# One expert's whole block copied by VectorE, and the value copies moved one slot earlier

### What does this kernel compute?

```python
def ffn(x, W1, b1, W2, b2, Wr, br):          # E = 8 experts, D = 128, F = 512
    logits = x @ Wr + br
    idx = argmax(logits); gates = softmax(logits)[idx]
    for ei in range(8):
        h = gelu(xf @ W1[ei] + b1[ei])
        y = h @ W2[ei] + b2[ei]
        out = out + y * (gf * (idxf == ei))[:, None]
def attn(x, ...):                            # 16 heads of 8, latent of 32, 8 x 256 rows
    lat = layernorm(x @ W_dkv) * ln_gamma + ln_beta
    q, k, v = rope(x @ W_q), rope(lat @ W_uk), lat @ W_uv
    return softmax(causal(q @ k.T / sqrt(8))) @ v @ W_o
x = x + attn(xn) + ffn(xn)                   # xn = layernorm(x); all float32
```

### Which lines change?

W1, b1, b2 and W2 of an expert now lie side by side in one input, so one copy of 1,156 columns (before: 644) brings a slot all its weights. TensorE's `second_half` reads W2 from that copy at a fixed address and reads no expert number. The weights are loaded by three transfers in place of one for W2 and two for the rest. ScalarE copies the values in the slot that makes their products, one slot earlier than before.

```diff
-W1W = F + FC + D
+WB2 = F + FC
+WW2 = WB2 + D
+WW = WW2 + FC * D
...
-        w1 = [sb(f"w1_{i}", [P, W1W]) for i in range(3)]
-        w2 = sb("w2", [P, E * FC * D])
+        w_of = [sb(f"w_of{i}", [P, WW]) for i in range(3)]
...
-            sp.dma_start(w2[:, :].rearrange("p (e c n) -> p e c n", e=E, c=FC),
-                         W2.rearrange("e (c p) n -> p e c n", p=P)).then_inc(s_w2, 16)
             sp.dma_start(w_o[:, :, :], W_o).then_inc(s_wo, 16)
...
-            load_w1(0, E // 2)
+            load_w(0, 3)
+            load_w(3, 6)
             sp.wait_ge(s_xn, TILES - TILES // 4)
             sp.wait_ge(s_xna, TILES // 4)
-            load_w1(E // 2, E)
+            load_w(6, E)
...
-                if 0 <= t - 12 < CHUNKS:
-                    c = t - 12
+                if 0 <= t - 11 < CHUNKS:
+                    c = t - 11
                     act.wait_ge(v_done, c + 1)
                     nc.scalar.activation(v_all[:, 4 * c:4 * c + 4, :].rearrange("p j d -> p (j d)"), p_v[:, :],
                                          ACT.Copy).then_inc(s_vc, 1)
...
-            def copy_w1(t):
+            def copy_w(t):
                 e = nc.vector.value_load(expert[0:1, t:t + 1], min_val=0, max_val=E - 1)
                 if t >= 3:
                     dve.wait_ge(y_copied, t - 2)
-                v.tensor_copy(w1[t % 3][:, :], w1_all[:, bass.ds(e * W1W, W1W)]).then_inc(w1_copied, 1)
+                v.tensor_copy(w_of[t % 3][:, :], w_all[:, bass.ds(e * WW, WW)]).then_inc(w_copied, 1)
...
             def second_half(t):
-                e = nc.tensor.value_load(expert[0:1, t:t + 1], min_val=0, max_val=E - 1)
                 pe.wait_ge(gelu_done, t + 1)
                 if t > 0:
                     pe.wait_ge(y_copied, t)
                 for c in range(FC):
-                    ins = mm(p_y[:, 0:D], hidT[t % 2][:, c * P:(c + 1) * P], w2[:, bass.ds(e * (FC * D) + c * D, D)],
+                    ins = mm(p_y[:, 0:D], hidT[t % 2][:, c * P:(c + 1) * P], w_of[t % 3][:, WW2 + c * D:WW2 + (c + 1) * D],
                              start=(c == 0), stop=(c == FC - 1))
                 ins.then_inc(y_done, 1)
```

More of the change, by code:

```diff
@@ L45, with layer_program @@
 NEG = -1.0e30
-def layer_program(nc, x, w_first, w_second, W_o, W1b, W2, ones, out):
+def layer_program(nc, x, w_first, w_second, W_o, W_e, ones, out):
     ctx = ExitStack()
@@ L55, in sem @@
             return ctx.enter_context(nc.semaphore(name))
-        w1_all = sb("w1_all", [P, E * W1W])
-        x_sb = w1_all[:, E * W1W - TILES * D:E * W1W].rearrange("p (j d) -> p j d", d=D)
+        w_all = sb("w_all", [P, E * WW])
+        x_sb = w_all[:, E * WW - TILES * D:E * WW].rearrange("p (j d) -> p j d", d=D)
         w_in = sb("w_in", [P, LOW + 2 * D])
@@ L183, in layer_program @@
         s_wo = sem("s_wo")
-        w1_loaded = sem("w1_loaded")
-        w1_copied = sem("w1_copied")
+        w_loaded = sem("w_loaded")
+        w_copied = sem("w_copied")
         s_again = sem("s_again")
-        s_w2 = sem("s_w2")
         s_ones = sem("s_ones")
@@ L320, in _, with load_w @@
                 sp.dma_start(stk[64 * c + ROWS:64 * c + SH, 1, :, :], ones).then_inc(s_ones, 16)
-            sp.dma_start(w2[:, :].rearrange("p (e c n) -> p e c n", e=E, c=FC),
-                         W2.rearrange("e (c p) n -> p e c n", p=P)).then_inc(s_w2, 16)
             sp.dma_start(w_o[:, :, :], W_o).then_inc(s_wo, 16)
-            def load_w1(lo, hi):
-                sp.dma_start(w1_all[:, lo * W1W:hi * W1W].rearrange("p (e f) -> p e f", f=W1W),
-                             W1b[lo:hi].rearrange("e p f -> p e f")).then_inc(w1_loaded, 16)
-            load_w1(0, E // 2)
+            def load_w(lo, hi):
+                sp.dma_start(w_all[:, lo * WW:hi * WW].rearrange("p (e f) -> p e f", f=WW),
+                             W_e[lo:hi].rearrange("e p f -> p e f")).then_inc(w_loaded, 16)
+            load_w(0, 3)
+            load_w(3, 6)
             sp.wait_ge(s_xn, TILES - TILES // 4)
             sp.wait_ge(s_xna, TILES // 4)
-            load_w1(E // 2, E)
+            load_w(6, E)
             def store_y(i):
@@ L573, in gelu_tile @@
                     ins = nc.scalar.activation(hidT[t % 2][:, c * P:(c + 1) * P], p_pre[t % 2][:, c * P:(c + 1) * P], ACT.Gelu,
-                                               bias=w1[t % 3][:, F + c:F + c + 1])
+                                               bias=w_of[t % 3][:, F + c:F + c + 1])
                 ins.then_inc(gelu_done, 1)
@@ L764, in copy_w1 @@
                     dve.wait_ge(y_copied, t - 2)
-                v.tensor_copy(w1[t % 3][:, :], w1_all[:, bass.ds(e * W1W, W1W)]).then_inc(w1_copied, 1)
+                v.tensor_copy(w_of[t % 3][:, :], w_all[:, bass.ds(e * WW, WW)]).then_inc(w_copied, 1)
             dve.wait_ge(s_expert, 1)
-            dve.wait_ge(w1_loaded, 32)
+            dve.wait_ge(w_loaded, 48)
             for t in range(3):
-                copy_w1(t)
+                copy_w(t)
             polish_root(s_latroot, 1, 6, slice(0, TILES))
@@ L827, in finish_y @@
                     dve.wait_ge(y_stored[i % 3], 16 * (i // 3))
-                v.tensor_tensor(y_sb[i % 3][:, odd, :], p_y[:, 0:D], w1[t % 3][:, F + FC:W1W], ALU.add).then_inc(y_copied, 1)
+                v.tensor_tensor(y_sb[i % 3][:, odd, :], p_y[:, 0:D], w_of[t % 3][:, WB2:WW2], ALU.add).then_inc(y_copied, 1)
             turn(0, 0)
@@ L853, in _ @@
                 if t + 3 < SLOT_TILES:
-                    copy_w1(t + 3)
+                    copy_w(t + 3)
             dve.wait_ge(s_lexp, 1)
@@ L1104, in first_half @@
             def first_half(t):
-                pe.wait_ge(w1_copied, t + 1)
+                pe.wait_ge(w_copied, t + 1)
                 pe.wait_ge(xsT_copied, t + 1)
@@ L1109, in first_half @@
                 for c in range(FC):
-                    ins = mm(p_pre[t % 2][:, c * P:(c + 1) * P], w1[t % 3][:, c * P:(c + 1) * P], xsT[t % 2][:, :],
+                    ins = mm(p_pre[t % 2][:, c * P:(c + 1) * P], w_of[t % 3][:, c * P:(c + 1) * P], xsT[t % 2][:, :],
                              start=True, stop=True)
@@ L1129, in _ @@
             key_products(0)
-            pe.wait_ge(s_w2, 16)
             for t in range(SLOT_TILES):
@@ L1189, in _ @@
             project(attn_last, to=p_last)
-_IN = ["x", "w_first", "w_second", "W_o", "W1b", "W2", "ones"]
+_IN = ["x", "w_first", "w_second", "W_o", "W_e", "ones"]
 def kernel(L0_attn_x, L0_attn_W_q, L0_attn_W_dkv, L0_attn_W_uk, L0_attn_W_uv, L0_attn_W_o, L0_attn_ln_gamma,
@@ L1228 @@
     b2 = np.broadcast_to(np.asarray(L0_ffn_b2)[:, None, :], (E, P, D))
-    W1b = np.concatenate([np.asarray(L0_ffn_W1), b1, b2], axis=2)
-    values = [L0_attn_x, w_first.astype(f32), w_second.astype(f32), w_out.reshape(P, 2, D), W1b, L0_ffn_W2,
+    W2 = np.asarray(L0_ffn_W2).reshape(E, FC, P, D).transpose(0, 2, 1, 3).reshape(E, P, FC * D)
+    W_e = np.concatenate([np.asarray(L0_ffn_W1), b1, b2, W2], axis=2)
+    values = [L0_attn_x, w_first.astype(f32), w_second.astype(f32), w_out.reshape(P, 2, D), W_e,
               np.ones((2, SLOTS, B * S), mybir.dt.np(BF16))]
```

### What does the profiler show before the change?

One profiled execution on the slowest core, in us unless ns is written; L12 is line 12 of the kernel. 1 busy time (PEld: TensorE's weight loads), 2 busy tenths in 40 slices (PEclk: granted clock), 3 DMA queues, 4 the chain that ended last, 5 costly groups with the idle time before them and its releaser, 6 DMA issues.

```text
span 248.6 us, 5011 instructions
## 1 busy us (share of the span) xinstructions
PE 196.3 (79%) x1760; PEld 128.2 (52%) x1760; DVE 148.2 (60%) x359; ACT 112.9 (45%) x227; POOL 102.2 (41%) x175
## 2 busy tenths in 40 slices
PE   0489145879697977775988869999999999996964
PEld 0386124667475666663967634444545545453543
DVE  3845788086646684112345485769888878871063
ACT  2430103464625455022344454866584756667510
POOL 6000517643324242101000025777776768688540
PEclk9999855799959999777699997999999999998665
DMA  7999401210555434425000015001020111112201
GB/s 214 257 249 335 192 0 42 57 42 11 149 182 171 128 101 135 166 75 133 25 21 26 22 46 171 16 19 46 20 58 24 50 36 40 38 38 56 66 6 42
DMA packets 20079, 21.79 MB, mean 88 GB/s; under 512 B 3620, under 2 KB 13220, under 8 KB 20052
## 3 DMA queue, kind: packets, MB, share of 16 engines
q1 hardware_dynamic: 15672, 17.35, 23.1%
q0 software_dynamic: 1248, 2.56, 4.4%
q10 hardware_dynamic: 3136, 1.57, 2.2%
HBM read 11.21 MB, written 3.72 MB: 60 GB/s over the span
## 4 chain that ended last, share of the span: by engine, by line
PE 57%; POOL 11%; ACT 11%; DVE 9%; issue 6%; DMA 2%; POOLq 0%; DVEq 0%
PE bank L1120 11%; PE wide L1110 9%; POOL probs_all L475 8%; ACT probs_all L633 6%; PE bank L1079 6%; PE bank L987 5%; PE bank L934 4%; PE bank L942 3%; ACT xn L573 3%; PE bank L1088 3%; PE bank L927 3%; POOL xn L467 3%; PE bank L998 3%; PE bank L983 2%; PE bank L1010 2%
## 5 line engine op out<-in xcount | busy, mean ns | idle before, releaser
L633 ACT ACTIVATE probs_all<-wide 128x1536 f32<-128x1536 f32 x32 | 46.4, 1451 | 33.7 <-PE wide L1019 31.5
L475 POOL TENSOR_SCALAR_AFFINE_SELECT probs_all<-probs_all 128x512 f32<-128x512 f32 x64 | 39.8, 646 | 46.3 <-ACT probs_all L633 45.5
L463 POOL DMA_INDIRECT xs<-xn_dram,token x23 | 27.6, 1198 | 56.6 <-PE wide L1102 46.6
L808 DVE TENSOR_REDUCE mx<-bank 128x2 f32<-128x512 f32 x64 | 41.1, 684 | 11.8 <-PE bank L998 11.3
L573 ACT ACTIVATE xn<-wide,w 128x128 f32<-128x128 f32 x92 | 26.3, 369 | 22.6 <-PE wide L1110 22.6
L1079 PE MATMUL bank<-probs_all,v_all_pads 128*32 128x128 f32 (+1 forms) x512 | 30.0, 355 | 5.9 <-POOL probs_all L475 5.3
L828 DVE TENSOR_TENSOR xn<-bank,w 128x128 f32<-128x128 f32 x23 | 6.7, 289 | 46.9 <-PE bank L1120 46.9
L1120 PE MATMUL bank<-w,xn 128*128 x184 | 30.5, 317 | 4.8 <-issue 2.4
L1110 PE MATMUL wide<-xsT,w 128*128 128x128 f32 x184 | 28.6, 305 | 6.9 <-issue 3.5
L1120 PEld LDWEIGHTS bank<-w,xn 128*128 128x128 f32 x184 | 26.7, 221 | 12.0 <-issue 12.0
L1110 PEld LDWEIGHTS wide<-xsT,w 128*128 128x128 f32 x184 | 26.5, 221 | 8.0 <-issue 4.0
(11 more groups left out here) (148 smaller groups left out, 267.8 us busy)
## 6 DMA issues: line engine op xcount, KB each, us to landing
stk<-part_early SPq DMA_DIRECT2D x24, 128.0 KB
stk<-probs_all SPq DMA_DIRECT2D x24, 128.0 KB
w_all<-in_W1b SPq DMA_DIRECT2D x2, 1288.0 KB, 9.8
ys_dram<-xn SPq DMA_DIRECT2D x11, 128.0 KB, 1.8
xn_dram<-xn ACTq DMA_DIRECT2D x2, 512.0 KB, 10.5
out_rows<-low SPq DMA_DIRECT2D x8, 128.0 KB, 1.9
rot<-inv_dram SPq DMA_DIRECT2D x28, 32.0 KB
w_all<-in_x ACTq DMA_DIRECT2D x2, 256.0 KB, 4.4
```

The source lines that it names most:

```text
L463: pool.indirect_dma_start(out=xs[t % XBUFS][:, :], out_offset=None, in_=xn_dram, in_offset=bass.IndirectOffsetOnAxis(token[:, t:t + 1], 0) ...
L475: pool.affine_select(out=rows, in_=rows, compare_op=ALU.is_ge, fill=0.0, base=0, pattern=[[0, G], [1, P]], channel_multiplier=-1).then_inc ...
L633: nc.scalar.activation(probs[s % 2], p_st[:, :], ACT.Exp, scale=float(HD) ** -0.5).then_inc(exp_done, 1)
L808: v.tensor_reduce(mx[:, pp, 1, c, uu, :], bk.rearrange("p (a n) -> p a n", n=S), AX.X, ALU.max).then_inc(sm_read, 1)
```

### How long did it take before?

| | |
|---|---|
| median of 3 runs (lowest, highest) | 259.6 us (250.63, 260.56) |
| the profiled execution | 250.63 us, span 248.6 us |
| TensorE matmul busy | 196.3 us, 79% of the span |
| TensorE weight load busy | 128.2 us, 52% |
| VectorE busy | 148.2 us, 60% |
| ScalarE busy | 112.9 us, 45% |
| GpSimd busy | 102.2 us, 41% |
| mean granted clock of TensorE | 0.882 |
| DMA | 20,079 packets, 21.79 MB |

### What happened to the run time?

Change in run time: -3.6%.

The kernel after took 247.41 us in the median of 12 runs (239.78 to 253.27), the kernel before, run beside it, 257.81 us in the median of 12 (247.64 to 261.03). The ratio is 0.9638 with a 95% interval of [0.9537, 0.9739]; it compares only the fastest runs of each kernel, three and three, with means of 240.2 and 249.3 us, while the medians are over all runs. Both kernels spread over 13 us from run to run, and the time follows the granted clock: the twelve runs of after reach from 239.78 us at a clock of 0.915 to 253.27 us at 0.856. The profiled execution is this last one, the slowest, so its span says little beside that of before; its waits can be compared, its sums of busy time only with the clock beside them.

The account below looks back on a forecast made before the run. The slot loop, about 37 to 145 us, was taken as bound by a chain almost wholly through TensorE. Terms -5.2, -4, +1.6, +1 and +0.5 gave -6 us, so about 244 or 253 from earlier runs; likeliest median 251 us, range 243 to 257.

Parts of the forecast that it names:

- The waits before the value products go, -5.2 us: Slot loop: value products wait for ScalarE's previous chunk copy behind a Gelu; copied a slot earlier, three waits go, -5.2 us.
- Whether the stops made the clock fall: Stretch of the value waits, clock 0.70 after 1.00: fewer stops could win 2 us or more back, or not.
- TensorE's read of the number goes, -4 us: Second products: the expert number's read shows in five slots with a drained queue, 2.4 and 1.7 us; gone, -4 us.
- The longer copy costs +1.6 us and +1 us for more slots that wait for it: VectorE's copy, 496 to 890 ns: +1.6 us in four TensorE waits, +1 in query or key slots set by VectorE.
- The first copies hold up the latent, +0.5 us: Start of the loop: VectorE's three first, longer copies hold up the latent's normalisation, +0.5 us.
- The copy as the rule of every slot, 260 us: Strongest counter-case: the longer copy sets every slot; 0.4 us in 20 slots costs 8 us, cancels the gain, leaves 260 us.
- The terms of the weights' part, -4 and +3: Weights' change without earlier value copies: number's read gone, -4 us, longer copy stays, +3 us; about 1 us less, ratio near 0.996.

### Why was the prediction right?

The forecast was 251 us, in a range of 243 to 257 us, by a sum of -6 us; the kernel took 247.41 us, 10.4 us below the median before. The direction held, and the largest term lay where it was forecast; three of the terms had the wrong size. The main cause of the outcome is that ScalarE copies the values in the slot of their products: this alone, with the weights as they were, took 247.17 us against 258.31 us, and three waits of TensorE, 5.2 us in all, were gone from its trace; everything else in the change, without it, took 257.23 us.

- *The waits before the value products go, -5.2 us.* All three went. But this term was mis-sized: the earlier copies alone brought 11.1 us in the medians of 4 and 7 runs. A straight line through 72 runs of all kernels with one slope for the clock (0.01 of the granted clock is 1.7 us) puts them 7.3 us below the kernel before at the same clock, with a standard error of 1.1. Where the 2 us beyond the waits come from, two standard errors, stays open. In the two traces, 5.7 us of idle time went, and 4.1 us of busy time with it as the clock stood at 0.96 in place of 0.87. The prediction had named the clock as worth "2 us or more back, or not". The trace with the earlier copies is of its quickest run, and the kernel after had a lower clock in its profiled loop than the kernel before, so the traces do not show that the clock is part of the change.
- *Whether the stops made the clock fall*, as the prediction thought possible, is not shown. In the kernel before, low stretches began 0.7 to 2.8 us behind the three waits of 1.7 us before the value products (the first in the midst of a stop for the read of an expert number). But the clock stayed at 1.00 for 20 us behind another stop of 1.8 us, at 80 us, and in the kernel after, without those waits, it stood at 0.50 from 100.4 to 117.5 us. With the waits filled by extra products the kernel was 2.8 us faster in the median but 1.1 us in the mean, less than the spread of its runs can tell from nothing. The mean clocks of the runs with the earlier copies alone (0.887, standard error 0.010) and of the kernel before (0.876, 0.005) do not differ clearly either. With the copies earlier and extra products of 3.8 us besides, the kernel was 1.6 us below the kernel before at the same clock (standard error 0.8), near the 5.2 - 3.8 = 1.4 us that the removed waits leave.
- *TensorE's read of the number goes, -4 us.* With the number read again and W2 taken from the resident weights, the kernel took 251.46 us against 247.41 us: 4.0 us, and 4.5 us at the same clock (standard error 1.1). This term was right. In the trace 4.2 us of stops went, and 1.2 us came back as waits for VectorE's copy.
- *The longer copy costs +1.6 us and +1 us for more slots that wait for it.* The waits for it rose from 6.9 to 9.4 us, by 2.5 us. That the sum came out is partly luck, as its parts were other than forecast. The length alone, with the number read by TensorE in both kernels, added 0.6 us of waits (8.2 us with 1,156 columns, 7.6 us with 644). Another 1.2 us came when the read went, as TensorE then reached the same copy sooner. The last 0.7 us (6.9 to 7.6 us) is no more than single traces differ by: with the value copies alone the waits were 6.4 us. The medians of the kernels with the wide and the narrow copy differ by more, 3.8 us, in 5 and 4 runs that each spread over 7 us, and by 1.7 us at the same clock (standard error 1.4). One copy grew by 274 ns, not 394: scaling the whole 496 ns by the columns scaled its fixed part too. The two sizes give 0.535 ns a column and about 152 ns besides.
- *The first copies hold up the latent, +0.5 us.* They did not: the key products start at 44.45 us before and at 44.70 us after, and that 0.25 us is there already at the first transpose.
- *The copy as the rule of every slot, 260 us.* It did not come: TensorE waited for the copy in 5 of the 23 slots, where it had been 4 before.

The terms of the weights' part, -4 and +3, were forecast at -1 us together, and alone it measured -1.1 us in the medians and -2.0 us at the same clock (standard error 1.1). At the same clock the whole change is worth 7.8 us (standard error 0.7), near the 7.1 us of idle time that left the loop; the rest of the 10.4 us between the medians goes with the clock of these runs.

The Trainium skill bears on two of these points. "TensorE: Matmul & The Clock Gate", in "HAM oscillation — how this bites in real kernels", tells of a kernel whose waits between its pieces of work, longer than the pieces, let the clock drop again, so that the next piece starts slow. The traces here agree only in part: in the kernel after, the first products behind a stop of 2.3 us started at 0.50 (83.5 us), but in the kernel before, the value products behind stops of 1.7 us all started at 1.00, and a stop of 1.8 us had no low stretch for 20 us behind it. "VectorE: DVE Perf Modes", in "What auto-detection actually checks", lets a copy from SBUF to SBUF with even sizes run at two elements a cycle; with that page's 0.96 GHz an estimate for 512 more float32 columns is 267 ns. The trace agrees, with 771 - 497 = 274 ns.

### What carries over to other kernels?

Where an engine takes its work from one queue, look for a small copy that stands behind a long piece which the waiting engine has only just released; moving it one turn earlier was here a change of two lines and worth as much as the whole. Price a moved or lengthened instruction from two sizes of it, not by scaling one duration, and read the cost in the waits for it. When time follows the clock from run to run, count the idle time that left the traces, and compare runs at the same clock, before a median of a few runs is believed.

### What did the runs show of the hardware?

- The time of a run went with its mean granted clock: the kernel before took 245.98 us at a mean clock of 0.918 and 261.42 us at 0.845, with nothing changed. By the microsecond the clock of the traces is at 1.00 or at 0.50 except where it changes, so 2.4 or 1.2 GHz; the eight instructions of one slot's second products take 1.16 us at the one and 2.07 us at the other.
- A read of a number by TensorE showed only where its queue had run dry before it: 0.6 us in three slots and 1.2 us in two in the kernel before, and nothing where matmuls were still queued. The longer ones took 0.9 us and 1.0 us in the kernel with the value copies alone and 1.4 us and 1.5 us in the one with filled waits, and what sets their length was not found.
- Low stretches lasted long while TensorE was busy: in the kernel after, the clock fell towards the end of two waits of 2.3 us, and stood at 0.50 for 10 us behind the one (TensorE busy for 9.9 us of them) and for 17 us behind the other (17.0 us busy).
